# Row-maximum pass of an attention kernel: on odd query tiles one bank goes through a ScalarE copy and a joint VectorE scan

**Trace summary.** One profiled execution on the slowest core, in us unless ns is written; L12 is line 12 of the kernel. 1 busy time (PEld: TensorE's weight loads), 2 busy tenths in 40 slices (PEclk: granted clock), 3 DMA queues, 4 the chain that ended last, 5 costly groups with the idle time before them and its releaser, 6 DMA issues. The chain is left out here.

```text
span 4776.0 us, 106063 instructions
## 1 busy us (share of the span) xinstructions
PE 4168.6 (87%) x34736; PEld 1931.1 (40%) x34736; DVE 3296.0 (69%) x4089; ACT 2667.4 (56%) x5088; POOL 474.1 (10%) x859
## 2 busy tenths in 40 slices
PE   5659999999999966999999355999999999994788
PEld 3313333333333336777777232333333333322555
DVE  2479898898889835212222357989888988964898
ACT  1218787888888830333333121888888888881111
POOL 6100000000000000111111310000000000000000
PEclk8869999999999985999999776999999999997899
DMA  2221111111111011444444232111111111102000
GB/s 38 69 89 28 39 38 34 37 40 38 35 35 40 22 53 55 177 157 158 159 161 160 68 98 79 30 41 42 42 39 36 42 43 42 40 16 60 9 13 13
DMA packets 173478, 288.39 MB, mean 60 GB/s; under 512 B 75475, under 2 KB 129062, under 8 KB 167974
## 3 DMA queue, kind: packets, MB, share of 16 engines
q1 hardware_dynamic: 156950, 156.47, 11.0%
q0 software_dynamic: 16016, 125.37, 7.6%
HBM read 227.71 MB, written 53.22 MB: 59 GB/s over the span
## 5 line engine op out<-in xcount | busy, mean ns | idle before, releaser
L453 DVE TENSOR_REDUCE Ac_tile_max<-Ac_ps_max 128x1 f32<-128x1024 f32 x1024 | 1204.0, 1219 | 166.7 <-PE Ac_ps_max L367 142.5
L453 DVE TENSOR_REDUCE Bc_tile_max<-Bc_ps_max 128x1 f32<-128x1024 f32 x1024 | 1204.0, 1219 | 155.6 <-PE Bc_ps_max L367 131.5
L431 ACT ACTIVATE Ac_probs<-Ac_ps_s 128x512 f32<-128x512 f32 x2048 | 1110.4, 596 | 311.8 <-PE Ac_ps_s L384 263.8
L431 ACT ACTIVATE Bc_probs<-Bc_ps_s 128x512 f32<-128x512 f32 x2048 | 1110.4, 596 | 299.6 <-PE Bc_ps_s L384 251.2
L384 PE MATMUL Ac_ps_s<-Ac_q_rows,Ac_k_rows 99*32 99x512 bf16 x8192 | 638.6, 385 | 17.7 <-issue 11.2
L384 PE MATMUL Bc_ps_s<-Bc_q_rows,Bc_k_rows 105*32 105x512 bf16 x8192 | 632.5, 385 | 6.5 <-ACT Bc_probs L431 6.5
L1484 DVE SCALAR_TENSOR_TENSOR Me_prod<-Me_ps_h,Me_wts,Me_gated 128x256 f32<-128x256 f32 (+1 forms) x273 | 131.8, 483 | 619.6 <-ACT Me_gated L1456 602.5
L395 PE MATMUL Ac_ps_o<-Ac_probs,Ac_v_ones 128*32 128x512 f32 x4096 | 540.8, 602 | 9.8 <-ACT Ac_out_t L437 6.9
L395 PE MATMUL Bc_ps_o<-Bc_probs,Bc_v_ones 128*32 128x512 f32 x4096 | 538.2, 601 | 10.0 <-ACT Bc_out_t L437 7.1
L1424 PE MATMUL Me_ps_h<-Me_rows_t,Me_wts 128*128 128x256 f32 (+1 forms) x2184 | 492.3, 382 | 7.5 <-DMA Me_wts<-in_experts,Me_which 7.5
L365 PE MATMUL Bc_ps_max<-Bc_k_rows,Bc_q_rows 54*128 54x512 bf16 x1024 | 408.7, 443 | 69.7 <-DMA Bc_low_half<-in_alibi 27.5
(11 more groups left out here) (296 smaller groups left out, 3427.4 us busy)
## 6 DMA issues: line engine op xcount, KB each, us to landing
M_slot_out<-Me_outs SPq DMA_DIRECT2D x39, 256.0 KB
Ac_q_rows<-A_parts_q SPq DMA_DIRECT2D x128, 64.0 KB
Ac_k_rows<-A_parts_k SPq DMA_DIRECT2D x64, 128.0 KB
Ac_spread<-A_inv SPq DMA_DIRECT2D x128, 64.0 KB, 2.0
Bc_q_rows<-B_parts_q SPq DMA_DIRECT2D x128, 64.0 KB
Bc_k_rows<-B_parts_k SPq DMA_DIRECT2D x64, 128.0 KB
Bc_spread<-B_inv SPq DMA_DIRECT2D x128, 64.0 KB, 1.9
A_parts_q<-Ap_partsq SPq DMA_DIRECT2D x24, 256.0 KB, 2.4
```

The source lines that it names most:

```text
L431: nc.scalar.activation(probs[n % PROBS][:], ps_s[bank_turn(h, n) % 3][:], ACT.Exp, scale=scale).then_inc(exp_done, 1)
L453: nc.vector.tensor_reduce(tile_max[:, h.slot % 2, n // QB, n % QB // MW:n % QB // MW + 1], ps_max[p % 2][:].rearrange("p a n -> p (a n)"), ...
```

**Timings so far.**

| what | value |
|---|---|
| median of 3 runs | 4784.64 us (4781.9 to 4787.27) |
| profiled execution, its own time | 4777.77 us |
| span of the profiled execution | 4776.0 us |
| busy in the span | PE 4168.6 (87%), DVE 3296.0 (69%), ACT 2667.4 (56%), POOL 474.1 (10%) |
| mean granted TensorE clock | 0.928 of full |
| maximum reduces, 128x1024, L453 | 2 x 1024, 1219 ns mean |
| exponentials, 128x512, L431 | 2 x 2048, 596 ns mean |
| copy of `ps_o` to SBUF, 128x512, L437, 600 to 1600 us | 24, 592 ns mean |
| 1000 to 1200 us (first attention) | PE 194.64, DVE 177.13, ACT 164.03 us busy of 200 |
| 3200 to 3400 us (second attention) | PE 195.96, DVE 178.67, ACT 165.81 us busy of 200 |

**Reference program.**

```python
def _L1_attn_ref(x, Wq, Wk, Wv, Wp, bp):
    ...
    score = jnp.einsum('bhnd,bhmd->bhnm', q, k) / SCALE + bias[None]
    attn = jax.nn.softmax(score, axis=-1)      # over 2048 keys, for 2048 queries
    out = jnp.einsum('bhnm,bhmd->bhnd', attn, v)
    ...
```

**Modification.** On odd query tiles the second pair of banks is taken differently: ScalarE copies bank 1 of the pair to SBUF (`max_copy`), VectorE runs `tensor_tensor_scan` over bank 0 and the copy (a running maximum, 512 positions), and GpSimd moves the last element of the scan's output (`joint`) into `tile_max`. That is one of four VectorE passes in every two query tiles. ScalarE's copy stands before the step's four exponentials in its program. In GpSimd's program the steps are written out by j: `keep_joint` in every odd step, `norm` at step 8 and `split_max` at step 9. `join_tiles` also waits for all eight `keep_joint` of its head.

```diff
@@ -142,6 +142,8 @@
         rest2 = sb("rest2", [128, KT], F32)
         zero = sb("zero", [128, KT], F32)
         max_parts = [sb(f"max_parts{s}", [128, 3, KT], BF16) for s in range(2)]
+        max_copy = [sb(f"max_copy{s}", [128, 512], F32) for s in range(2)]
+        joint = [sb(f"joint{s}", [128, 512], F32) for s in range(2)]
 
         ps_max = [pm(f"ps_max{s}", [128, MW, 512], F32) for s in range(2)]
         ps_s = [pm(f"ps_s{s}", [128, SW, 512], F32) for s in range(3)]
@@ -155,6 +157,8 @@
         max_scored = sem("max_scored")
         max_reduced = sem("max_reduced")
         row_done = sem("row_done")
+        max_copied = sem("max_copied")
+        joint_kept = sem("joint_kept")
         split_step = sem("split_step")
         scored = sem("scored")
         exp_done = sem("exp_done")
@@ -327,6 +331,13 @@
                 pool.wait_ge(split_step, h.n * SPLITS + 4)
                 nc.gpsimd.tensor_tensor(parts[2], rest2[:], zero[:], ALU.add).then_inc(split_step, 1)
 
+            def keep_joint(h, t):
+
+                p = t * 2 + 1
+                pool.wait_ge(max_reduced, h.n * NM + p + 1)
+                nc.gpsimd.tensor_tensor(tile_max[:, h.slot % 2, t, 1:2], joint[t // 2 % 2][:, 511:512], zero[:, 0:1], ALU.add
+                                        ).then_inc(joint_kept, 1)
+
             def norm(h):
                 pool.wait_ge(spread_in, (h.n + 1) * 16 * QB)
                 pool.wait_ge(kept[h.slot % 2], 16 * QB * (h.turn * 2 + h.c // 2 + 1))
@@ -335,17 +346,25 @@
 
             for s in range(3):
                 fetch_v(Head(0, s))
+            for t in range(1, KT, 2):
+                keep_joint(Head(0, 0), t)
             split_max(Head(0, 0))
+            for t in range(1, AHEAD, 2):
+                keep_joint(Head(0, 1), t)
 
             def step(h, after):
-                if after >= 3:
-
-                    pool.wait_ge(pv_done, h.n * KT)
-                    fetch_v(h.ahead(3))
-                if not h.first:
-                    norm(h.ahead(-1))
-                if after:
-                    split_max(h.ahead(1))
+                for j in range(KT):
+                    found = ahead_of(j, after)
+                    if found and found[1] % 2:
+                        keep_joint(h.ahead(found[0]), found[1])
+                    if j == 2 and after >= 3:
+
+                        pool.wait_ge(pv_done, h.n * KT)
+                        fetch_v(h.ahead(3))
+                    if j == 8 and not h.first:
+                        norm(h.ahead(-1))
+                    if j == KT - AHEAD - 1 and after:
+                        split_max(h.ahead(1))
 
             every_head(pool, step)
             norm(Head(0, heads - 1))
@@ -436,8 +455,25 @@
                 act.wait_ge(normed, h.n + 1)
                 nc.scalar.copy(out_t[h.slot % 2][:], ps_o[:]).then_inc(out_copied, 1)
 
+            def copy_tile(h, t):
+
+                p = t * 2 + 1
+                act.wait_ge(max_scored, h.n * NM + p + 1)
+                if h.at_least(1) or t >= 4:
+                    act.wait_ge(max_reduced, h.n * NM + p - 7)
+                nc.scalar.copy(max_copy[t // 2 % 2][:], ps_max[p % 2][:, 1, :]).then_inc(max_copied, 1)
+
+            for t in range(1, KT, 2):
+                copy_tile(Head(0, 0), t)
+            for t in range(1, AHEAD, 2):
+                copy_tile(Head(0, 1), t)
+
             def step(h, after):
                 for p in range(NS):
+                    if p % (QB // SW) == 0:
+                        found = ahead_of(p // (QB // SW), after)
+                        if found and found[1] % 2:
+                            copy_tile(h.ahead(found[0]), found[1])
                     exps(h, p)
                     if p == QB // SW - 1 and not h.first:
                         copy_out(h.ahead(-1))
@@ -450,12 +486,22 @@
             def reduce_one(h, p):
                 n = p * MW
                 dve.wait_ge(max_scored, h.n * NM + p + 1)
+                t = p // 2
+                if p % 2 and t % 2:
+
+                    dve.wait_ge(max_copied, h.n * (KT // 2) + t // 2 + 1)
+                    if h.at_least(1) or t >= 4:
+                        dve.wait_ge(joint_kept, h.n * (KT // 2) + t // 2 - 1)
+                    nc.vector.tensor_tensor_scan(joint[t // 2 % 2][:], ps_max[1][:, 0, :], max_copy[t // 2 % 2][:], -3.0e38,
+                                                 ALU.max, ALU.max).then_inc(max_reduced, 1)
+                    return
                 nc.vector.tensor_reduce(tile_max[:, h.slot % 2, n // QB, n % QB // MW:n % QB // MW + 1],
                                         ps_max[p % 2][:].rearrange("p a n -> p (a n)"), AX.X, ALU.max).then_inc(max_reduced, 1)
 
             def join_tiles(h):
 
                 dve.wait_ge(max_reduced, (h.n + 1) * NM)
+                dve.wait_ge(joint_kept, (h.n + 1) * (KT // 2))
                 if h.at_least(1):
 
                     dve.wait_ge(split_step, h.n * SPLITS)
```

**Forecast.** TensorE, ScalarE and VectorE were taken as tied in one loop in both attention cores. Over some 31 heads a layer, 31 x (1.8 + 0.8) + 31 x (1.8 + 3.4) = 242 us on 4784.6: about 5020 us, range 4900 to 5090.

**After the run.** Slower: a run takes 5.3% more time than it did.

| | before | after |
|---|---|---|
| median us | 4784.5 | 5040.85 (5026.7 to 5048.63) |
| ratio, 95% interval | 1 | 1.0532 [1.0506, 1.0558] |
| profiled execution: span, us | 4776.0 | 5043.6 |
| mean granted TensorE clock | 0.928 | 0.912 |
| DVE busy, us | 3296.0 | 3312.3 |

The change makes the kernel 256 us slower. These are the groups by line of the kernel after (busy us, mean ns of one, idle time just before them and what ended it). They answer to the reduce row of the table of before and to the scans of the earlier trace rows; the last two rows have nothing like them there.

The account below looks back on a forecast made before the run.

Parts of the forecast that it names:

- The scan doesn't relieve VectorE: VectorE in both attention cores: a scan of 512 positions takes an estimated 1.28 us, the reduce it replaces 1.22 us.
- The copy lengthens each pair of tiles by 0.23 us: ScalarE's steady steps: a copy of about 0.57 us before the exponentials takes a pair from 5.10 to 5.33 us, 1.8 us a head.
- The joining waits for the normalisation: Joining on VectorE, behind GpSimd's last keep and normalisation: 0.8 us a head left in the first attention, 3.4 in the second.
- slower steps ahead of the joining: Steps before each head's joining: being slower, they take about 1.2 us off VectorE's stand of 2.4 or 5.0 us.
- slack in the loop: Loop around each head's joining: slack takes perhaps 0.4 us more off VectorE's stand.
- The way to the other side: Steady loop: scan at one position a cycle, pair loses 0.2 us, joining wait hidden, 4685 us; faster by over 0.2%: 0.05.

**Why the time was forecast nearly right, and by which wrong steps.**

The forecast was 5020 us and the kernel took 5040.85, a loss of 256 us where the forecast's sum gives 242 (which makes 5027 us, put down as 5020). That the total came out so near is in good part luck: of its two terms one, of some 110 us, was not there, and the other, of 130 us, measured 259 by itself.

**The main cause** is an order on GpSimd. The joining of the row maxima on VectorE now waits for GpSimd's last keep, and the keep stands in GpSimd's program behind the normalisation of the head before, which waits for a DMA. VectorE waits 2.95 us in the mean in each of 56 heads, TensorE stands with it, and behind 43 of these stands its granted clock falls to 0.50 for a few us. This was shown from both sides: with the normalisation moved behind the split, and every copy and scan kept, the kernel takes 4832.9 us; the kernel of before (4784.5 us) with nothing but that wait added takes 5045.7 us.

**The scan doesn't relieve VectorE: right.** The forecast stretched scans of 8 and 32 positions (173 and 226 ns) to 1.28 us for 512. It takes 1.22 us, the same as the 1024-wide reduce, as a scan of one bank costs 1221 ns where a reduce goes over two in 1220. From 32 to 512 positions it is 2.07 ns a position. A reduce goes from 32 numbers in SBUF in 186 ns to 1024 in PSUM in 1220 ns, 1.04 ns a number. The Trainium skill says in "DVE: opcode table, instruction layouts, handler registers and perf-mode slots", section "Datapath and trigger behaviour", that the built-in `tensor_tensor_scan` "runs at half throughput"; the traces agree, as 2.07 is twice 1.04.

**The copy lengthens each pair of tiles by 0.23 us: wrong.** This term of 1.8 us a head, some 110 us in all, is not there: a pair takes 5.10 us before and after. It was mis-sized at two places. The copy holds ScalarE for 0.48 us and not for 0.57, and the exponentials behind it run closer together (four in 2.14 us, not 2.28), because before they had been following TensorE. The busy time of the exponentials contained the pace at which TensorE fed them. The worry behind the term had ground, though, as the room is used up: a second copy a pair, added to the kernel with the normalisation moved, makes a pair 5.45 us and the kernel 135 us longer. What the copy, the scan and the keeps do cost, 48 us, lies elsewhere: 0.41 us a head where the joining waits for the keep itself, the step in which ScalarE makes two copies, and the first heads of a layer.

**The joining waits for the normalisation: right mechanism, size too small.** The forecast was 0.8 us a head in the first attention and 3.4 in the second, 130 us; the kernel of before with the wait alone added loses 259 us, 4.6 in each of 56 heads. Three things were wrong with it. It took 1.2 us off the wait for slower steps ahead of the joining, and 0.4 us for slack in the loop, but the steps were not slower and the wait came out whole. It judged each attention by one head; in the second that was a head whose normalisation began 3.4 us behind its joining, while over 56 heads of the trace of before the median of this distance is 1.4 us, and only three are above 3. The median, the normalisation and the keep, 1.4 + 1.27 + 0.19 = 2.9 us, come close to what VectorE then waited, 2.95 us. (From its own two heads the forecast's figures are 2.46 and 4.92 us; it wrote 2.4 and 5.0.) And its price ended with the wait, while a stand of TensorE has a second price: behind it the granted clock was 0.50. Ten matmuls without use in the gap, after which it stayed at 1.00 in 53 of 56 heads, make the changed kernel 52 us faster, 4988.8 us. In the kernel with the wait alone, 3.1 of the 4.6 us a head are VectorE's wait (172.8 us in all); filling the gap brought 0.9 us a head in the changed kernel; what makes up the rest was not isolated. The Trainium skill, in "TensorE: Matmul & The Clock Gate", section "What's actually happening", tells of a clock gate that is set by how busy the engine has recently been, between 1.2 and 2.4 GHz; here the clock fell behind 43 of the 56 stands, and behind 3 where they were filled.

**The way to the other side**, a scan at one position a cycle that frees VectorE and shortens the loop, didn't come about: the scan took 1221 ns for 512 positions, 2.4 ns each with its fixed cost, as long as the reduce. What paces the 5.10 us of a pair was not isolated. After the change, as before, VectorE still waits some 0.25 us a pair for TensorE.

**What to carry to other kernels.**

When an engine gets a small new duty that another engine waits for, look at what stands ahead of it in that engine's program, and above all for a wait on a DMA: here 0.19 us of work cost 208 us by its place in the order, and moving the normalisation behind it gives them back. Before pricing work added to an engine that another one feeds, take the time of its instructions where they run back to back: here four exponentials took 2.14 us back to back and 2.28 us when fed. Judge a distance between two events over all the heads, not over the one that happens to be in the window.

**What was not expected of the hardware.**

A stand of TensorE costs more than its length: behind 4 us with 0.98 us of work the granted clock fell from 1.00 to 0.50 from about 1049, and it was at 1.00 again by 1053, while the work had resumed at 1046.5. Filling the gap with useless matmuls was worth 52 us (4988.8 against 5040.9 us). A copy of 128x512 from PSUM lasts 0.59 us on ScalarE, but the next instruction starts 0.46 to 0.49 us after it, so its price is the distance between the starts.
